# Second attention layer: row maxima before or after the next unit's scores on TensorE

## The diff under test

In every unit k > 0 that has a `rows` of the next element, the first of them now stands before `score(i, k + 1)` on TensorE's queue. Nothing else differs.

```diff
                 for k in range(NU):
-                    if k + 1 < NU:
-                        score(i, k + 1)
                     quota = rows_at[k]
                     if k > 0 and quota and left:
                         rows(i + 1, left.pop(0))
                         quota -= 1
+                    if k + 1 < NU:
+                        score(i, k + 1)
                     for t in of_unit[k]:
                         total(i, t)
                     for _ in range(quota if left else 0):
```

## The program it belongs to

```python
q = x @ Wq.T + bq
k = x @ Wk.T + bk
v = x @ Wv.T + bv
scores = jnp.einsum('bsd,btd->bst', q, k) * scaling
weights = jax.nn.softmax(scores, axis=-1)
attn = jnp.einsum('bst,btd->bsd', weights, v)
return attn @ Wo.T + bo
```

## The kernel as it stood

| what | value |
|---|---|
| time, median of 3 runs | 2935.36 us (2933.25 to 2936.2) |
| the profiled execution: time, span | 2935.41 us, 2932.4 us |
| mean granted TensorE clock | 0.904 of full speed |
| busy in the whole span: PE, DVE, ACT | 2465.0, 2184.9, 1333.8 us |
| the touched attention's scores on PE, first and last start | 1916.4, 2077.4 us |
| 2002.0 to 2022.5 us (one batch element): PE, DVE, ACT busy | 20.32, 13.44, 10.49 of 20.50 us, clock 1.00 |
| 1916.4 to 1940.0 us (the first element): PE busy | 22.68 of 23.60 us, clock 0.81 |
| the maximum over 128 x 1024 on DVE (line 622) | 1.215 us mean, x64 |

### One profiled run, no edit

The page is one execution under the profiler, slowest core; times in us unless marked ns, Lnnn a source line. Parts: engine busy times, 40 slices in busy tenths (PEclk is TensorE's granted clock), DMA queues, the critical chain, the costliest instruction groups (busy, mean ns, idle before and its releaser), DMA issues. The chain is left out here.

```text
span 2932.4 us, 36530 instructions
## 1 busy us (share of the span) xinstructions
PE 2465.0 (84%) x13198; PEld 952.5 (32%) x13198; DVE 2184.9 (75%) x3331; ACT 1333.8 (45%) x2234; POOL 655.3 (22%) x732
## 2 busy tenths in 40 slices
PE   3335999999999999999999659599478989659997
PEld 2222333333333333333333333223133333423332
DVE  5686999999999999999766444566576764357776
ACT  2022555555555555555655434445334554423332
POOL 0475334333333333330000110100222221100000
PEclk9556999999999999999999769689789999679998
DMA  3232111111111111110000000000000000000001
GB/s 116 68 104 77 50 44 56 47 46 57 44 48 53 47 51 52 44 51 9 1 1 1 1 5 1 1 1 1 4 1 2 1 1 2 1 18 1 1 1 29
DMA packets 50417, 83.42 MB, mean 28 GB/s; under 512 B 23160, under 2 KB 33400, under 8 KB 50240
## 3 DMA queue, kind: packets, MB, share of 16 engines
q0 software_dynamic: 24576, 67.14, 7.9%
q1 hardware_dynamic: 25664, 13.96, 1.8%
HBM read 78.24 MB, written 2.10 MB: 27 GB/s over the span
## 5 line engine op out<-in xcount | busy, mean ns | idle before, releaser
L1724 ACT ACTIVATE l0a_ex<-l0a_p_s 128x512 f32<-128x512 f32 x1024 | 555.9, 594 | 595.4 <-PE l0a_p_s L1588 591.7
L1885 DVE TENSOR_REDUCE l0a_down<-l0a_p_m 128x1 f32<-128x1024 f32 x512 | 624.6, 1220 | 139.0 <-PE l0a_p_m L1571 138.4
L1511 POOL DMA_INDIRECT tkd_patch<-pixels,tk_I_all x512 | 507.0, 990 | 714.3 <-DVE tkd_half L1795 572.6
L1600 PE MATMUL l0a_p_z<-l0a_ex,l0a_V_two 128*64 128x512 f32 x2048 | 553.6, 619 | 0.2 <-ACT l0a_ex L1724 0.2
L1588 PE MATMUL l0a_p_s<-l0a_q_full,l0a_K_two 64*128 64x512 f32 x2048 | 526.8, 593 | 10.3 <-ACT l0a_ex L1724 10.3
L1101 DVE TENSOR_REDUCE q1a_part<-q1a_p_r 128x4 f32<-128x512 f32 x288 | 180.5, 684 | 87.3 <-PE q1a_p_r L933 68.4
L1571 PE MATMUL l0a_p_m<-l0a_K_bf,l0a_q_bf 64*128 64x512 bf16 x1024 | 202.7, 393 | 25.9 <-DVE l0a_down L1885 25.9
L1588 PEld LDWEIGHTS l0a_p_s<-l0a_q_full,l0a_K_two 64*128 64x128 f32 x2048 | 198.3, 191 | 35.7 <-ACT l0a_ex L1724 20.6
L1041 ACT ACTIVATE q1a_ex<-q1a_p_s 128x1024 f32<-128x1024 f32 (+1 forms) x192 | 145.5, 808 | 135.4 <-PE q1a_p_s L980 134.4
L2280 PE MATMUL m1e_p_a<-m_X_all,m1e_w_in 64*128 64x512 f32 x352 | 179.5, 623 | 18.5 <-DVE m1e_spread L2381 17.0
L1571 PEld LDWEIGHTS l0a_p_m<-l0a_K_bf,l0a_q_bf 64*128 64x128 bf16 x1024 | 49.5, 93 | 437.8 <-issue 254.4
(11 more groups left out here) (392 smaller groups left out, 3392.5 us busy)
## 6 DMA issues: line engine op xcount, KB each, us to landing
tks_patch<-patches SPq DMA_DIRECT2D x8, 1024.0 KB, 7.0
tkd_patch<-pixels,tk_I_all POOLq DMA_INDIRECT x512
l0a_q_full<-l0a_shift SPq DMA_DIRECT2D x128, 4.0 KB
out_tokens<-g_hid SPq DMA_DIRECT2D x1, 2048.0 KB, 11.1
m1e_w_in<-w SPq DMA_DIRECT2D x2, 340.0 KB
q1a_Q_all<-q1a_shift SPq DMA_DIRECT2D x32, 4.0 KB
m1e_w<-w SPq DMA_DIRECT2D x1, 320.0 KB
l1a_q_full<-l1a_shift SPq DMA_DIRECT2D x16, 4.0 KB
```

The lines of the kernel that those rows point to most:

```text
L1511: nc.gpsimd.indirect_dma_start(out=patch[r][:, n, :], out_offset=None, in_=d["pixels"], in_offset=bass.IndirectOffsetOnAxis(ap=I_all[:, ta ...
L1600: nc.tensor.matmul(p_z[e * C:(e + 1) * C, :], V_two[:, b % 2, t, :], ex[:, (2 * u + e) % RE, :], start=(t == 0), stop=(t == T - 1)).then_i ...
L1724: nc.scalar.activation(ex[:, c % RE], p_s[c % 3][:], ACT.Exp).then_inc(exp_done, 1)
L1885: reduce(down[i % 2][:, t:t + 1], p_m[:], AX.X, ALU.max, negate=True).then_inc(m_taken, 1)
```

## Expected

TensorE was taken as the limit in the second attention layer, busy 20.32 of 20.50 us per element. Six elements at 1.35 us plus 0.3 for the first made 8.4, so 2943.8 us, range 2939.0 to 2946.5.

## On the chip

The kernel needs nearly the same time, 0.25% more.

The changed kernel takes 2943.51 us (median of 8 runs, 2941.8 to 2946.51) against 2935.52 us for the kernel before (8 runs, 2933.25 to 2939.08). The ratio is 1.0025 with a 95% interval of 1.0016 to 1.0034: slower by 8.0 us by the medians, between 4.7 and 10.0. The profiled execution took 2942.01 us with a span of 2940.3 us, at a mean granted clock of 0.903 against 0.904. All engines but TensorE have their work in the same order as before.

A forecast was written before the change was run, and what follows sets the result against it.

The forecast's parts named there:

- the wait for the copy: In unit 1, the moved product overwrites the bank ScalarE still copies to q_full; TensorE idles 0.94 us per batch element.
- the change costs more than 0.2%: Whole kernel: slower by over 0.2%, chance 0.82; within 0.2% had 0.15, faster by over 0.2% had 0.03.
- A loss of 0.10 us in each of about four units: Scores to scores takes 2.51 us instead of 2.41, as no product between scores and totals covers the totals' weight load.
- The wait for the maximum that frees a bank: The second product of a side-by-side pair may wait 0.1 us once for VectorE's maximum.
- The first element: It runs partly at the lower clock, where the copy is nearly hidden, and pays about 0.3 us.
- The strongest way to no slowdown: Side-by-side products hide neighbours' weight loads better, returning 0.2 us in four units of seven elements, 5.6 us; about 2935.4 us.

## Review

### Why the prediction was right

The main cause of the 8.0 us (2935.52 to 2943.51) is that TensorE, busy 20.32 of 20.50 us per batch element in this stage, now waits. The product of row maxima put in front of the scores of unit 2 overwrites the PSUM bank that ScalarE is still copying to `q_full`. Before, those scores filled nearly all of the time of the copy; now TensorE stands idle behind it for 0.94 us in each of six elements. A second wait of 0.23 us, for VectorE's maximum to free the buffer of a later product, comes with the scores of unit 4. An element takes 21.57 us where it took 20.48, and the stage, measured from the first to the last start of the elements' output products, 147.2 instead of 140.6.

With the new order in that one unit alone the stage took 145.7 us. With the copy also made before the exponentials instead of behind them it took 140.1 us and the kernel 2936.20, level with its own runs of the kernel before, 2935.78. Those two kernels differ in nothing else, so the wait for the copy is shown to be the cost of that unit.

- The forecast was 2943.8 us, from a sum of 8.4: six elements at 1.35 and 0.3 for the first. The direction and the main mechanism were right, and the time is within 0.3 us. Part of that closeness is luck: the stage itself lost 6.6 us, 1.09 per element, so the sum was 1.8 us too large for what it describes, and 1.4 us of the measured median that is unassigned and within its uncertainty makes up for it. That the change costs more than 0.2%, as forecast at 0.82, is likely and not certain: the ratio is 1.0025, its interval begins at 1.0016.
- The wait for the copy was forecast at 0.94 us per element. The step to unit 2's scores grew by 1.16, of which 0.22 is the moved product: 0.94, as forecast. The forecast left out that the kernel before paid some 0.08 for the same copy already, so the change added 0.86.
- A loss of 0.10 us in each of about four units, from two products side by side, was the term that was mis-sized; it measured nothing. It was summed from 2.07 us for scores and totals in units without products plus 0.22 for each of two products, that is 2.51; the trace shows 2.40, where 2.41 was before. In the units without products the scores' weight loads and their matmuls start at the same moment, and the totals start 1.06 us behind the scores (1995.17 to 1996.23 before). Behind a product the scores' weights are loaded ahead, and the totals start 0.95 us behind the scores (1988.80 to 1989.75 after). That difference of 0.11 was counted as a cost of the new order, and it is none. The Trainium skill says on the page "PSUM — Partial Sum Buffer", section "Engine vs sequencer instructions", that a weight load may overlap matmuls in flight while matmuls keep program order; the trace agrees, with the scores' weight loads starting at 1988.57, the same moment as the product before them, and their matmul at 1988.80.
- The wait for the maximum that frees a bank, forecast at 0.1 us once, was 0.23. Beside the copy's 0.94 the terms came to 0.15 per element (0.23 less the 0.08) instead of 0.41.
- The first element was to pay 0.3 us and paid 0.05 (24.96 us after, 24.91 before, from first scores to output). It runs partly at the lower clock (0.50 granted until 1924 us), where the copy was nearly done when TensorE reached the second product: the two products at 1922.85 took 1.04 us together, with no wait printed between the matmuls. The wait for VectorE is there as in the others; the clock came back a little earlier after the change (0.74 granted from 1924 to 1925 us, 0.50 before), which may have paid for it. That last point was not tested.
- The strongest way to no slowdown, products side by side giving back 0.2 us in each of four units, did not happen: they give back 0.01.

Neither wait alone is the remedy. With the copy made earlier and all four units in the new order, 0.74 of the 1.09 us per element stayed: the third and fourth product stand side by side, and the fourth then waited 0.59 us for VectorE, whose maxima take 1.215 us each on two buffers, and a later one 0.22. With only the product that meets the copy put back in its old place, 0.75 stayed, 4.5 us of the stage. So the copy's wait is what TensorE loses the most time to in the changed kernel, and without it most of the same time would be lost to VectorE. In the old order the copy and the maxima both had scores or totals beside them.

The remaining 1.4 us outside the stage was not explained: delaying everything behind the stage by 6.5 us in the kernel before cost 6.9 us (3.5 to 8.8), which shows no price of a later start and can't exclude one of that size.

### What to carry to other kernels

On an engine that works its queue in order and is the limit, look for each instruction that will wait and leave in front of it what doesn't depend on that wait; here scores of 1.02 us had covered all but 0.08 us of the wait for a copy of 1.02 us. Before moving an instruction up, compare the moment its operand or buffer comes free with the moment it would now be reached. When one wait is taken away, work out where the next one falls: taking away the copy's 0.94 us was worth 0.35 per element as long as VectorE's chain stood behind it.

### What the runs showed that was not expected

- Where no one waits, two bf16 products side by side take no more of TensorE than the same two spread between scores and totals: 2.40 against 2.41 us per unit. Weight loads left in the open at one place were hidden at another.
- A copy of 1.02 us on an engine with much slack (ScalarE was busy 10.49 of 20.50 us) is worth 0.4 us of the stage when made earlier in the old order (140.6 to 140.2), and 5.6 us when TensorE waits for it (145.7 to 140.1).
- The stages behind, same code in all kernels, took from 846.8 to 850.6 us in single profiled executions (the largest with the new order in unit 1 only, 2091.1 to 2941.7). That spread is nearly half the effect under study; only the distances within the stage settled the cause.
